# Wide cross-attention: maxima of 256 keys in step with the score tiles, part of the softmax sums added on VectorE, weighted sums one step behind

## The chip, the cores and the metric

One Trainium2 chip, all 8 cores, each with its own example of the batch and no traffic between cores. The time is device microseconds of the slowest core for one launch. The trace is that of core 1, the slowest in the profiled execution.

## The reference, cut to what matters

A network of four layers (attention, then a feed-forward part each) runs over 256 tokens of width 128 per core, with a context of 1601 rows of width 64. The change lies in one stage of layer 1, the second attention, from the tokens to the context, with 16 heads of width 32:

```python
q = jnp.einsum('bsc,hcd->bhsd', xn, wq)
k = jnp.einsum('btc,hcd->bhtd', yn, wk)
v = jnp.einsum('btc,hcd->bhtd', yn, wv)
a = jax.nn.softmax(jnp.einsum('bhsd,bhtd->bhst', q, k) * D ** (-0.5), axis=-1)
o = jnp.einsum('bhst,bhtd->bhsd', a, v)
o = o.transpose(0, 2, 1, 3).reshape(x.shape[0], x.shape[1], H * D)
x_out = x + o @ li1_w + li1_b
```

All of it is float32.

## The kernel before

`wide_cross` holds the stage. The 16 heads go in 8 pairs p; a head has 32 rows of the TensorE array, and pair p uses the 64 rows that pair p+1 leaves free. The 1601 keys make 13 tiles of 128 keys (the last has 65), taken two at a time in 7 steps T = 0 to 6. S is 256 queries, CH is 401 keys, KSTEPS is 7.

For a pair the kernel first finds each query's largest score, so that the exponentials stay in range. That is a separate set of products (`max_product`, L1707, queries on the output partitions), 8 items for a pair: 2 halves of the queries by 4 chunks of 401 keys, both heads in one item, in two PSUM banks. VectorE reduces an item to two columns of `mx` (`reduce`, L1856). After the eighth, VectorE's "cut" (L1870) takes the largest of the chunks with its sign turned, GpSimd splits it into two bf16 pieces (L1914, L1916), TensorE turns them into rows ("neg", L1732), and ScalarE copies these to SBUF (L1833).

A score step then makes transposed scores, keys on the partitions (L1755: two tiles by two heads), and adds the negated maxima to them by a product with ones (L1776). ScalarE takes the exponential of each head's bank (L1842) into `probs`, a ring of 4 steps. The "weigh" of a step multiplies the probabilities by the values (L1792) and by ones for the softmax's sums (L1798), in the two halves of PSUM bank 7. After a pair's seventh weigh ScalarE takes that bank out ("take", L1849), and later the "turn" multiplies by the output weights on TensorE (L1809, L1811), and VectorE divides by the sums and adds (L1878, L1884).

`wide_plan` writes the order down once, as a list of steps; each engine walks it and does its own part, in that order. The maxima of pair p+1 are made during the score steps of pair p: two items at T = 0 and at T = 3, one at T = 1, 2, 4, 5, none at T = 6. The cut of pair p+1 stands behind step 5, its neg behind step 6, then the last weigh and the take. The turn of pair p-1 stands in step 1 of pair p. Weigh T-1 stands behind the scores of T.

Scores, neg and the projections share a ring of three PSUM banks. A score step needs two, so its second bank is the one that the first exponential of the step before gives back. Maxima and turns share two pairs of banks. A score step with T = 0 moreover waits, ahead of all its products, until ScalarE has copied the pair's neg:

```python
wait_bank_reuse(pe, ("scores", p, T, 1))
if T == 0:
    wait_bank_free(pe, ("neg", p))
```

In the last pair, which has no maxima to make, products that nobody reads (L1761) stand in their place.

Of the kernel before, what the change touches and what calls it, by code (L numbers as in the profile page):

```python
# [20 lines left out]
P = 128  # L21
# [1568 lines left out]

KSTEPS = (KT + 1) // 2
PAIRS = H // 2
RINGS = 4
WCH = 4 * CH

# [9 lines left out]

def wide_plan():

    maxes = {(p, T): [] for p in range(-1, PAIRS) for T in range(KSTEPS)}
    for p in range(PAIRS - 1):  # L1610
# [9 lines left out]
    for i in range(8):  # L1620
        plan.append(("pair", "max", 0, i))
        plan += [("bank",) + e for e in ahead[2 * i:2 * i + 2 + (i == 7)]]
    plan += [("cut", 0), ("bank", "neg", 0)]
    for p in range(PAIRS):
        for T in range(KSTEPS):
            plan.append(("scores", p, T, tuple(maxes[p, T])))
            if p + 1 < PAIRS and T == 5:
                plan.append(("cut", p + 1))
            if T == 1 and p:
                plan.append(("pair", "turn", p - 1))  # L1630
            if T:
                plan.append(("weigh", p, T - 1))
            plan += [("bank",) + e for e in extra[p, T]]
        if p + 1 < PAIRS:
            plan.append(("bank", "neg", p + 1))
        plan += [("weigh", p, KSTEPS - 1), ("take", p)]
    plan.append(("pair", "turn", PAIRS - 1))
# [12 lines left out]

def wide_cross(nc, k, scale, ct, xt, wq, wk, wv, w1, xo):

    plan, banks, pairs = wide_plan()
    with ExitStack() as ctx:
        def sb(name, shape, dt=F32):
            return k.sb(name, shape, dt, ctx)

        qf, kf, v = sb("qf", [P, GT, S]), sb("kf", [P, GT, WCH]), sb("v", [P, KT, H * 32])
        pr = sb("probs", [P, RINGS, 2, 2 * S])  # L1660
        oc, rden = sb("oc", [P, 2, 2 * S]), sb("rden", [P, QT, 2])
        ones_f, ones_b, pick = sb("ones_f", [P, 32]), sb("ones_b", [P, P], BF16), sb("pick", [P, 2])
        mx, negm = sb("mx", [P, 2, 8, 2]), sb("negm", [P, 2, QT, 2])
        pc, nq = sb("max_pieces", [P, 2, QT, 4, 32], BF16), sb("neg_rows", [P, 2, S], BF16)
        bank_full, bank_free, pair_full, pair_free, pv_done, taken, placed, cut, rden_ready, summed_out, half_out, set_up = sems(
            nc, ctx, "bank_full", "bank_free", "pair_full", "pair_free", "pv_done", "taken", "placed", "cut",
            "rden_ready", "summed_out", "half_out", "set_up")
        obank, lbank = k.ps[:, 7, 0:S], k.ps[:, 7, S:2 * S]

# [20 lines left out]
        def rows(p, i):  # L1690
            at = 32 * (2 * (p % 2) + i)
            return slice(at, at + 32)
# [1 line left out]
        def column(p, T):  # L1694
            return p * KSTEPS + T

        def item(i):
            return P * (i // 4), min(CH * (i % 4), LC - CH)

        block = ctx.enter_context(nc.Block())  # L1700

        @block.tensor
        def _(pe):
            def max_product(of, i):
                tok, lo = item(of[2])
                r, n = rows(of[1], i), of[1] // 2
                return pe.matmul(two(of)[:, i, 0:CH], qf[r, n, tok:tok + P], kf[r, n, lo:lo + CH], start=True, stop=True)  # L1707

            for step in plan:
                kind = step[0]  # L1710
# [25 lines left out]
                elif kind == "pair" and step[1] == "max":  # L1736
                    of = step[1:]
                    if of[2] == 0:
                        wait_bank_free(pe, ("qproj", 0))
                    if of[2] < 4:  # L1740
                        wait_bank_free(pe, ("kproj", 0, of[2]))
                    wait_pair_reuse(pe, of)
                    max_product(of, 0)
                    max_product(of, 1).then_inc(pair_full, 1)
                elif kind == "scores":
                    p, T, items = step[1:]
                    n, tiles = p // 2, tiles_of(T)
# [4 lines left out]
                    for at, t in enumerate(tiles):  # L1752
                        m = rows_in(t)
                        for i in range(2):
                            pe.matmul(o[i][0:m, S * at:S * at + S], kf[rows(p, i), n, P * t:P * t + m], qf[rows(p, i), n, :],  # L1755
                                      start=(at == 0), stop=False)
                        if p == PAIRS - 1 and at == 0:
                            if T == 0:
                                wait_pair_reuse(pe, ("turn", p))
                            for j in range(2):  # L1760
                                pe.matmul(two(("turn", p))[:, j, 0:CH], qf[rows(p - 1, j), n, 0:P], kf[rows(p - 1, j), n, 0:CH],  # L1761
                                          start=True, stop=True)
                        if at < len(items):
                            of = items[at]
                            if of[2] == 0 and of[1] % 2 == 0:
                                if of[1] == 4:
                                    wait_bank_free(pe, ("qproj", 1))
                                wait_bank_free(pe, ("kproj", of[1] // 2, 3))
                            wait_pair_reuse(pe, of)
                            max_product(of, 0)  # L1770
                            max_product(of, 1).then_inc(pair_full, 1)
# [6 lines left out]
                elif kind == "weigh":  # L1778
# [15 lines left out]
                    for at, t in enumerate(tiles):  # L1794
                        m = rows_in(t)
                        for i in range(2):
                            c = 32 * (2 * i + at)
                            ins = pe.matmul(lbank[c:c + 32, :], ones_f[0:m, :], pr[0:m, ring, i, S * at:S * at + S],  # L1798
                                            start=False, stop=(2 * T + at >= KT - 2))
# [16 lines left out]
        def _(act):  # L1816
            for step in plan:
# [16 lines left out]
                elif kind == "scores":  # L1834
                    p, T = step[1], step[2]
                    s, m, wide = column(p, T), rows_in(2 * T), S * len(tiles_of(T))
                    if s >= RINGS:
                        act.wait_ge(pv_done, s - RINGS + 1)
                    for i in range(2):
# [12 lines left out]
        def _(dve):  # L1852
            def reduce(of):
                p, i = of[1], of[2]
                dve.wait_ge(pair_full, pairs[of] + 1)
                dve.tensor_reduce(mx[:, p % 2, i, :], two(of)[:, :, 0:CH], AX_X, ALU.max).then_inc(pair_free, 1)  # L1856

            for step in plan:
                kind = step[0]
# [4 lines left out]
                        reduce(of)  # L1864
                elif kind == "cut":
                    p = step[1]
                    dve.wait_ge(pair_free, pairs["max", p, 7] + 1)
                    if p >= 2:
                        dve.wait_ge(cut, 2 * p - 2)
                    dve.tensor_reduce(negm[:, p % 2, :, :], mx[:, p % 2, :, :].rearrange("p (q c) j -> p q j c", c=4), AX_X,  # L1870
                                      ALU.max, negate=True).then_inc(placed, 1)
                elif kind == "pair":
                    p, of = step[2], step[1:]
                    dve.wait_ge(pair_full, pairs[of] + 1)
# [808 lines left out]
```

## Time and profile before

| | |
|---|---|
| Median of 3 runs | 664.45 us (664.27 to 666.01) |
| The profiled execution | 664.86 us |
| Its span on core 1 | 663.1 us |
| Spans of the 8 cores | 653.9 to 663.1 us |
| Wide cross-attention on core 1 | about 250 to 424 us |
| Maxima of the first pair, with the projections | 252.3 to 269.4 us |
| Score steps of the eight pairs | from 269.41 us on |
| An ordinary pair (326.85 to 345.03) | 18.18 us |
| Mean granted TensorE clock, core 1 | 0.863 |

The profiled execution took 1.8 us more than its span, and 0.4 us more than the median.
### The profile page before, as it was taken

To read this page: it belongs to the slowest core of one execution; us is meant where nothing else is said; L and a number is where in the kernel's file an instruction comes from. 1 tells how busy PE (TensorE), PEld (TensorE's weight loads), DVE (VectorE), ACT (ScalarE), POOL (GpSimd) and SP (SyncE) were. 2 spreads that over 40 slices of the span, in tenths; PEclk is the share of its full clock that TensorE was granted. 3 is DMA by queue.
4 is the path that set the end of the run, shared out by engine and by line. 5 is a ranking of instruction groups with operands and counts; after the bars stand their busy time and mean duration, and the time that the engine had idled before them with its cause. 6 is when DMAs were issued, how large, how long until landed. Compare 5 with 4: busy or idle time off the path is not lost. (4 is left out here: it accounts for less than half of the span.)

```text
span 663.1 us, 11578 instructions; the slowest of 8 cores (653.9 to 663.1 us)
## 1 busy us (share of the span) xinstructions
PE 523.1 (79%) x4690; PEld 260.3 (39%) x4690; DVE 336.3 (51%) x634; ACT 274.0 (41%) x453; POOL 89.9 (14%) x173
## 2 busy tenths in 40 slices
PE   4299678988689779999899999776871656988854
PEld 2266322322256553454454555452441322232222
DVE  2344779970443553544444542243817247888144
ACT  3133036879022245544544434421231212577931
POOL 2420000000323450000000000114103020000012
PEclk9999659989785989999999989996585675799975
DMA  5390000000260000000000000006015400000000
GB/s 113 33 203 17 2 0 1 2 1 2 64 179 18 21 6 0 2 1 2 1 1 2 1 2 1 1 5 119 1 52 124 87 25 0 1 2 2 1 1 8
DMA packets 22162, 18.33 MB, mean 28 GB/s; under 512 B 7886, under 2 KB 18286, under 8 KB 22110
## 3 DMA queue, kind: packets, MB, share of 16 engines
q1 hardware_dynamic: 22014, 17.40, 12.6%
q8 instruction: 37, 0.61, 0.4%
q0 software_dynamic: 96, 0.20, 0.1%
q14 instruction: 15, 0.12, 0.1%
HBM read 10.12 MB, written 0.13 MB: 15 GB/s over the span
## 5 line engine op out<-in xcount | busy, mean ns | idle before, releaser
L1546 DVE TENSOR_REDUCE mx<-ps 128x2 f32<-128x802 f32 (+1 forms) x158 | 124.0, 829 | 27.6 <-PE ps L1457 26.7
L1514 ACT ACTIVATE probs<-ps 128x1024 f32<-128x1024 f32 (+1 forms) x104 | 101.5, 1041 | 23.7 <-PE ps L1445 23.4
L1856 DVE TENSOR_REDUCE mx<-ps 128x2 f32<-128x802 f32 x64 | 62.3, 991 | 78.6 <-PE ps L1707 78.6
L1842 ACT ACTIVATE probs<-ps 128x512 f32<-128x512 f32 (+1 forms) x112 | 57.3, 563 | 68.8 <-PE ps L1776 68.8
L1457 PE MATMUL ps<-kt,qs 64*128 64x401 bf16 x256 | 61.8, 402 | 20.4 <-DVE mx L1546 17.0
L1473 PE MATMUL ps<-probs,v 128*9 128x256 f32 (+1 forms) x832 | 67.6, 396 | 0.4 <-ACT probs L1514 0.4
L1755 PE MATMUL ps<-qf,kf 32*128 32x256 f32 (+1 forms) x416 | 60.3, 404 | 9.1 <-ACT probs L1842 6.2
L1707 PE MATMUL ps<-kf,qf 32*128 32x401 f32 x256 | 57.3, 542 | 0.0
L1445 PE MATMUL ps<-qs,kt 64*128 64x256 bf16 (+1 forms) x416 | 47.2, 286 | 11.3 <-ACT qs L1506 7.9
L1755 PEld LDWEIGHTS ps<-qf,kf 32*128 32x128 f32 (+1 forms) x416 | 34.9, 182 | 36.3 <-ACT probs L1842 23.1
L1457 PEld LDWEIGHTS ps<-kt,qs 64*128 64x128 bf16 x256 | 15.3, 97 | 74.3 <-DVE mx L1546 58.9
L111 PE MATMUL ps<-steady,identb 128*128 128x512 bf16 x92 | 28.5, 448 | 10.3 <-PEq L2361 4.6
L1792 PE MATMUL ps<-probs,v 128*32 128x256 f32 (+1 forms) x416 | 36.1, 396 | 0.0
L1798 PE MATMUL ps<-probs,ones_f 128*32 128x256 f32 (+1 forms) x416 | 34.8, 384 | 0.0
L1445 PEld LDWEIGHTS ps<-qs,kt 64*128 64x128 bf16 (+1 forms) x416 | 18.9, 99 | 34.3 <-ACT probs L1514 18.5
L814 ACT ACTIVATE probs<-ps 128x768 f32<-128x768 f32 (+1 forms) x16 | 14.6, 917 | 28.6 <-PE ps L731 16.8
L153 POOL TENSOR_TENSOR rstd<-var_eps,mhalf 128x1 f32<-128x1 f32 x26 | 14.4, 555 | 83.9 <-DVE var_eps L147 83.5
L1585 POOL CAST max_pieces<-negm 128x8 bf16<-128x8 f32 x8 | 1.5, 194 | 167.2 <-DVE negm L1551 167.2
L1707 PEld LDWEIGHTS ps<-kf,qf 32*128 32x128 f32 x256 | 20.6, 185 | 5.7 <-issue 3.6
L1473 PEld LDWEIGHTS ps<-probs,v 128*9 128x9 f32 (+1 forms) x832 | 12.9, 89 | 24.0 <-issue 17.9
L1500 ACT ACTIVATE v<-ps 128x432 f32<-128x432 f32 (+1 forms) x10 | 4.8, 482 | 40.9 <-PE ps L1422 40.9
L853 DVE RECIPROCAL rden<-ps 128x256 f32<-128x256 f32 x8 | 14.1, 1757 | 14.9 <-PE ps L774 14.9
(377 smaller groups left out, 768.5 us busy)
## 6 DMA issues: line engine op xcount, KB each, us to landing
kt<-k SPq DMA_DIRECT2D x12, 400.2 KB, 8.2
kt<-ones_rows SPq DMA_DIRECT2D x4, 400.2 KB, 5.2
li<-in_L_xattn_a_li_w SPq DMA_DIRECT2D x5, 256.0 KB, 4.0
ctx_s<-in_ctx_t SPq DMA_DIRECT2D x2, 400.2 KB, 5.1
qs<-q_pieces SPq DMA_DIRECT2D x9, 64.0 KB, 9.4
wq<-in_l_wq SPq DMA_DIRECT2D x2, 256.0 KB, 4.1
wk<-in_l_wk SPq DMA_DIRECT2D x2, 256.0 KB, 4.2
wv<-in_l_wv SPq DMA_DIRECT2D x2, 256.0 KB, 4.8
```

The lines of the kernel that those rows point to most:

```text
L111: pe.matmul(k.ps[:, bank, :], k.identb[:], k.steady[:], start=True, stop=True)
L1445: ins = pe.matmul(pair[0:m, j, S * i:S * i + S], kt[half, g, P * t:P * t + m], qs[half, g, :], start=True, stop=True)
L1457: ins = pe.matmul(bank(step, i)[:, 0:CH], qs[half, g, tok:tok + P], kt[half, g, lo:lo + CH], start=True, stop=True)
L1473: ins = pe.matmul(obank[32 * jj:32 * jj + 9, :], v[0:m, t, 9 * h:9 * h + 9], pr[0:m, u % 3, at:at + S], start=(t == 0), stop=(t == KT - 1))
L1514: act.activation(pr[0:m, u % 3, :], pair[0:m].rearrange("p a n -> p (a n)"), ACT.Exp, scale=scale).then_inc(s_free, 1)
L1546: dve.tensor_reduce(mx[:, n % 2, i0:i0 + count], src, AX_X, ALU.max).then_inc(freed(step), 1)
L1707: return pe.matmul(two(of)[:, i, 0:CH], qf[r, n, tok:tok + P], kf[r, n, lo:lo + CH], start=True, stop=True)
L1755: pe.matmul(o[i][0:m, S * at:S * at + S], kf[rows(p, i), n, P * t:P * t + m], qf[rows(p, i), n, :], start=(at == 0), stop=False)
L1792: ins = pe.matmul(obank[c:c + 32, :], v[0:m, t, 32 * h:32 * h + 32], pr[0:m, ring, i, S * at:S * at + S], start=(T == 0), stop=False)
L1798: ins = pe.matmul(lbank[c:c + 32, :], ones_f[0:m, :], pr[0:m, ring, i, S * at:S * at + S], start=False, stop=(2 * T + at >= KT - 2))
L1842: act.activation(pr[0:m, s % RINGS, i, 0:wide], bank(of)[0:m, 0:wide], ACT.Exp, scale=scale).then_inc(bank_free, 1)
L1856: dve.tensor_reduce(mx[:, p % 2, i, :], two(of)[:, :, 0:CH], AX_X, ALU.max).then_inc(pair_free, 1)
```

## The change

- A maxima item is now 512 keys of one half of the queries as two blocks of 256, four products; 7 items a pair, one in each score step, T = 6 too. The last item of a pair is thus made in its last step.
- The cut stands behind step 6, the turn of pair p-1 behind step 6 of pair p and its weigh, and neg directly behind the turn. The last weigh and the take of a pair move behind the score products of the next pair's first step.
- Steps 0, 1, 3 and 5 have no sum products. VectorE adds their probabilities (1024 columns of float32, both inputs in SBUF) into `acc`: three additions a pair, behind steps 2, 4 and 6. The last weigh has four more products, ones by `acc`.
- The ring of `probs` has five steps in place of four. A score step now waits for the maxima's banks ahead of its first product.

```diff
-RINGS = 4
+RINGS = 5
+ADDED = (1, 3, 5)
...
-        for i, T in enumerate((0, 0, 1, 2, 3, 3, 4, 5)):
-            maxes[p, T].append(("max", p + 1, i))
+    maxes = {(p, T): [("max", p + 1, T)] if p + 1 < PAIRS else [] for p in range(PAIRS) for T in range(KSTEPS)}
...
+    for T in range(KSTEPS):
+        plan.append(("pair", "max", 0, T))
+        plan += [("bank",) + e for e in ahead[17 * T // KSTEPS:17 * (T + 1) // KSTEPS]]
...
             plan.append(("scores", p, T, tuple(maxes[p, T])))
-            if p + 1 < PAIRS and T == 5:
+            if T == KSTEPS - 1 and p + 1 < PAIRS:
                 plan.append(("cut", p + 1))
-            if T == 1 and p:
-                plan.append(("pair", "turn", p - 1))
+            if T - 1 in ADDED:
+                plan.append(("add", p, T - 1))
             if T:
                 plan.append(("weigh", p, T - 1))
+            elif p:
+                plan += [("weigh", p - 1, KSTEPS - 1), ("take", p - 1)]
             plan += [("bank",) + e for e in extra[p, T]]
+        if p:
+            plan.append(("pair", "turn", p - 1))
         if p + 1 < PAIRS:
             plan.append(("bank", "neg", p + 1))
-        plan += [("weigh", p, KSTEPS - 1), ("take", p)]
...
+            def max_products(of, at):
+                tok, lo = item(of[2], at)
+                n = of[1] // 2
+                for i in range(2):
+                    r = rows(of[1], i)
+                    ins = pe.matmul(two(of)[:, i, S * at:S * at + S], qf[r, n, tok:tok + P], kf[r, n, lo:lo + S], start=True,
+                                    stop=True)
+                return ins
...
+                        wait_pair_reuse(pe, of)
+                    if p == PAIRS - 1 and T == 0:
+                        wait_pair_reuse(pe, ("turn", p))
+                    for at in range(2):
...
+                        for of in items:
+                            ins = max_products(of, at)
...
+                    if T == KSTEPS - 1:
+                        pe.wait_ge(added_up, ADDS * p + ADDS)
+                        for at in range(2):
+                            for i in range(2):
+                                c = 32 * (2 * i + at)
+                                ins = pe.matmul(lbank[c:c + 32, :], ones_f[:], acc[:, p % 2, i, S * at:S * at + S],
+                                                start=False, stop=True)
...
+                elif kind == "add":
+                    p, T = step[1], step[2]
+                    s = column(p, T)
+                    wait_bank_free(dve, ("scores", p, T, 1))
...
+                        dve.wait_ge(added_up, adds_for(p, T) - 1)
+                        old = acc[:, p % 2, :, :]
+                    dve.tensor_tensor(acc[:, p % 2, :, :], old, pr[:, s % RINGS, :, :], ALU.add).then_inc(added_up, 1)
```

## Rows read from the trace of the kernel before

**Rows 1.** The page: TensorE's granted clock in 40 equal slices, in tenths.

```profile
PEclk9999659989785989999999989996585675799975
```

**Rows 2.** Timeline, an ordinary step (T = 4 of pair 3) and the next one's start.

```profile
337.58 0.48 PE L1755 MATMUL ps<-qf,kf 32*128 32x256 f32 x2
...
338.86 0.64 PE L1792 MATMUL ps<-probs,v 128*32 128x256 f32 x8
...
339.02 1.09 ACT L1842 ACTIVATE probs<-ps 128x512 f32<-128x512 f32 x2 [1.14 <-PE ps L1776]
...
339.31 0.61 PE L1798 MATMUL ps<-probs,ones_f 128*32 128x256 f32 x8
...
339.86 0.48 PE L1755 MATMUL ps<-qf,kf 32*128 32x256 f32 x2
```

**Rows 3.** Timeline, a step with two maxima items (T = 3 of pair 3).

```profile
335.01 0.48 PE L1755 MATMUL ps<-qf,kf 32*128 32x256 f32 x2
...
336.57 0.64 PE L1792 MATMUL ps<-probs,v 128*32 128x256 f32 x8
```

**Rows 4.** Timeline, the first two steps of the last pair.

```profile
404.25 0.48 PE L1755 MATMUL ps<-qf,kf 32*128 32x256 f32 x2
...
406.34 0.48 PE L1755 MATMUL ps<-qf,kf 32*128 32x256 f32 x2 [0.74 <-ACT probs L1842]
```

**Rows 5.** Timeline, the starts of steps 0, 1 and 2 of pair 4.

```profile
345.03 0.48 PE L1755 MATMUL ps<-qf,kf 32*128 32x256 f32 x2
...
347.45 0.48 PE L1755 MATMUL ps<-qf,kf 32*128 32x256 f32 x2 [0.79 <-ACT probs L1842]
...
350.92 0.48 PE L1755 MATMUL ps<-qf,kf 32*128 32x256 f32 x2
```

**Rows 6.** Timeline, from the last maxima item to the cut, with step 6.

```profile
340.86 0.99 DVE L1856 TENSOR_REDUCE mx<-ps 128x2 f32<-128x802 f32 x1 [1.29 <-PE ps L1707]
...
341.89 0.17 DVE L1870 TENSOR_REDUCE negm<-mx 128x4 f32<-128x16 f32 x1
342.12 0.20 POOL L1914 CAST max_pieces<-negm 128x4 bf16<-128x4 f32 x1 [17.69 <-DVE negm L1870]
...
342.14 0.65 PE L1755 MATMUL ps<-qf,kf 32*65 32x256 f32 x4
342.40 0.22 POOL L1916 TENSOR_TENSOR max_pieces<-negm,max_pieces 128x4 bf16<-128x4 f32 x1
...
342.83 0.64 PE L1792 MATMUL ps<-probs,v 128*32 128x256 f32 x8
```

**Rows 7.** Timeline, the first pair's neg and first scores.

```profile
268.57 0.27 PE L1732 MATMUL ps<-identb,max_pieces 128*128 128x128 bf16 x2 [0.30 <-POOL max_pieces L1916]
...
269.41 0.48 PE L1755 MATMUL ps<-qf,kf 32*128 32x256 f32 x2 [0.57 <-ACT neg_rows L1833]
```

**Rows 8.** Groups of VectorE by line, other stages: busy, mean ns of one.

```profile
L845 DVE TENSOR_REDUCE mx<-ps 128x4 f32<-128x1024 f32 x8 | 9.5, 1222 | 9.3 <-PE ps L707 9.2
...
L1966 DVE TENSOR_TENSOR w_number<-w_number,w_power 128x1120 f32<-128x1120 f32 x1 | 1.3, 1325 | 0.0
```

**Rows 9.** Timelines of VectorE and GpSimd in other stages.

```profile
498.24 3.21 POOL L1156 TENSOR_TENSOR kf<-kf,k 128x1601 f32<-128x1601 f32 x1 [7.37 <-PEq L2303]
498.39 3.09 DVE L2315 TENSOR_TENSOR rp<-logits,rm 128x16 f32<-128x16 f32 x1
...
647.02 0.93 POOL L2185 TENSOR_TENSOR h<-silu,up 128x352 f32<-128x352 f32 x1 [1.92 <-ACT up L2132]
...
650.60 0.53 DVE L1966 TENSOR_TENSOR f_number<-f_number,f_power 128x352 f32<-128x352 f32 x1
...
650.81 1.09 POOL L2185 TENSOR_TENSOR h<-silu,up 128x352 f32<-128x352 f32 x1 [2.87 <-ACT up L2132]
```

**Rows 10.** Stretches: length, busy time of PE, PEld, DVE, ACT, POOL, granted clock.

```profile
385.90:389.30 3.40, 2.61 (x28) 1.80 (x26) 2.46 (x3) 2.05 (x4) 0.00 (x0) 1.00 0.00 0
389.30:392.70 3.40, 3.40 (x30) 1.86 (x31) 1.31 (x5) 0.12 (x1) 0.00 (x0) 0.50 0.00 0
```

More of the change, by code:

```diff
@@ L1626, in wide_plan @@
             plan.append(("scores", p, T, tuple(maxes[p, T])))
-            if p + 1 < PAIRS and T == 5:
+            if T == KSTEPS - 1 and p + 1 < PAIRS:
                 plan.append(("cut", p + 1))
-            if T == 1 and p:
-                plan.append(("pair", "turn", p - 1))
+            if T - 1 in ADDED:
+                plan.append(("add", p, T - 1))
             if T:
                 plan.append(("weigh", p, T - 1))
+            elif p:
+                plan += [("weigh", p - 1, KSTEPS - 1), ("take", p - 1)]
             plan += [("bank",) + e for e in extra[p, T]]
+        if p:
+            plan.append(("pair", "turn", p - 1))
         if p + 1 < PAIRS:
             plan.append(("bank", "neg", p + 1))
-        plan += [("weigh", p, KSTEPS - 1), ("take", p)]
-    plan.append(("pair", "turn", PAIRS - 1))
+    plan += [("weigh", PAIRS - 1, KSTEPS - 1), ("take", PAIRS - 1), ("pair", "turn", PAIRS - 1)]
     banks, pairs = {}, {}
@@ L1695, in column, with item, adds_for @@
             return p * KSTEPS + T
-        def item(i):
-            return P * (i // 4), min(CH * (i % 4), LC - CH)
+        def item(T, at):
+            i = 2 * T + at
+            return P * (i // KSTEPS), min(S * (i % KSTEPS), LC - S)
+        def adds_for(p, T):
+            return ADDS * p + sum(1 for a in ADDED if a <= max(T, 1))
         block = ctx.enter_context(nc.Block())
@@ L1703, in _ @@
         def _(pe):
[L1704 to L1707, printed above, removed]
+            def max_products(of, at):
[6 more added lines that the diff above has]
+                return ins
             for step in plan:
@@ L1751, in _ @@
                         wait_bank_free(pe, ("neg", p))
[L1752 to L1759, printed above, removed]
-                            for j in range(2):
[L1761 to L1771, printed above, removed]
@@ new lines, in _ @@
+                    for of in items:
+                        if of[2] == 0 and of[1] % 2 == 0:
+                            if of[1] == 4:
+                                wait_bank_free(pe, ("qproj", 1))
+                            wait_bank_free(pe, ("kproj", of[1] // 2, 3))
+                        wait_pair_reuse(pe, of)
+                    if p == PAIRS - 1 and T == 0:
+                        wait_pair_reuse(pe, ("turn", p))
+                    for at in range(2):
+                        if at < len(tiles):
+                            t = tiles[at]
+                            m = rows_in(t)
+                            for i in range(2):
+                                pe.matmul(o[i][0:m, S * at:S * at + S], kf[rows(p, i), n, P * t:P * t + m],
+                                          qf[rows(p, i), n, :], start=(at == 0), stop=False)
+                        for of in items:
+                            ins = max_products(of, at)
+                        if p == PAIRS - 1 and at < len(tiles):
+                            for j in range(2):
+                                r = rows(p - 1, j)
+                                pe.matmul(two(("turn", p))[:, j, 0:S], qf[r, n, 0:P], kf[r, n, 0:S], start=True, stop=True)
@@ L1772, in _ @@
+                    if items:
+                        ins.then_inc(pair_full, 1)
                     m, wide = rows_in(tiles[0]), len(tiles)
@@ L1793, in _ @@
                                             pr[0:m, ring, i, S * at:S * at + S], start=(T == 0), stop=False)
[L1794 to L1799, printed above, removed]
+                    if T != 0 and T not in ADDED:
+                        for at, t in enumerate(tiles):
+                            m = rows_in(t)
+                            for i in range(2):
+                                c = 32 * (2 * i + at)
+                                ins = pe.matmul(lbank[c:c + 32, :], ones_f[0:m, :], pr[0:m, ring, i, S * at:S * at + S],
+                                                start=False, stop=False)
+                    if T == KSTEPS - 1:
+                        pe.wait_ge(added_up, ADDS * p + ADDS)
+                        for at in range(2):
+                            for i in range(2):
+                                c = 32 * (2 * i + at)
+                                ins = pe.matmul(lbank[c:c + 32, :], ones_f[:], acc[:, p % 2, i, S * at:S * at + S],
+                                                start=False, stop=True)
                     ins.then_inc(pv_done, 1)
@@ L1838, in _ @@
                         act.wait_ge(pv_done, s - RINGS + 1)
+                        q, U = (s - RINGS) // KSTEPS, (s - RINGS) % KSTEPS
+                        if U == 0 or U in ADDED:
+                            act.wait_ge(added_up, adds_for(q, U))
                     for i in range(2):
```

35 lines of the change are left out of this document (18 added, 17 removed).

## The prediction

> **What bounds the kernel now.** I read the page's forty slices first: the change lies in slices 16 to 26, where the granted clock is full but for one slice [rows 1], so TensorE's products have their 2.4 GHz length there. Then I read the timeline of the stage pair by pair. What the reader is to see is that TensorE is packed. An ordinary step runs from 337.58 to 339.86, 2.28 us: scores and one maxima item take 1.28, the weigh takes 1.00, and the next step's first product follows at once [rows 2]. The exponentials take 1.09 of the 2.28 and VectorE one reduction of 0.99 [rows 2, 6], so neither is the bound. TensorE stands still in one place a pair: step 1 can't start until step 0's first exponential has given a PSUM bank back, and step 0 has no weigh to fill the time (0.79 us) [rows 5].
>
> But a second limit lies close under the first. From a step's start to its first exponential are 1.44 us (337.58 to 339.02), and one exponential is about 0.6 [rows 2]. So the next step can't start before some 2.05. The last pair's step 0 shows this chain alone: one item's worth of products, no weigh, and the next step starts 2.09 us later, released by the exponential [rows 4]. An ordinary step stands 0.19 above that floor. Whatever TensorE work is taken out beyond 0.19 a step is not gained.
>
> **The change, part by part.**
>
> *Sums.* A pass of four products 256 wide is 0.216 us: a weigh is 1.00 and has four of them and about 0.11 of change-over, and the two of the values take 0.45 with the start [rows 2]. A weigh without sums thus takes 1.00 - 0.43 = 0.57. A step with it would be 1.28 + 0.57 = 1.85, and so goes to the chain's 2.09. Each pair has such weighs in steps 1, 2, 4 (of T = 0, 1, 3) and 6 (of T = 5). The sums fall by 8 x 3 x 0.43 = 10.4 us of TensorE work, but steps 1, 2 and 4 give 0.19 each over an ordinary 2.28.
>
> *Maxima.* An item was two passes 401 wide for each head, now four of 256. In an ordinary step these run on rows that the scores leave free, and end no later than these: still 1.28. The steps with two items shrink from 1.56 to 1.28 [rows 2, 3]. Step 6 had no item; its scores take 0.69 [rows 6]. Now four passes, 0.86, plus 0.2 of loading and change-over as in a step, 1.07.
>
> *The last weigh.* It moves behind the next pair's first scores, where it fills the 0.79 us stall. With sums and the four products by `acc` it takes 1.00 + 0.43. Step 0: 1.28 + 1.43 = 2.71, against 2.42 now (345.03 to 347.45). Step 1 sheds the turn: it is 3.47 now, 2.09 afterwards [rows 5].
>
> *The cut and neg.* Here the change opens a wait. Now the maxima end in step 5, and all of step 6 (0.69) and its weigh hide the way through VectorE and GpSimd; the last weigh hides ScalarE's copy. Afterwards, from step 6's start: the item's products end and the reduction starts at about 1.18 (it is 1.00 now for the shorter item, 339.86 to 340.86); reducing 1024 elements takes 1.22 [rows 8]; the cut, 0.03 behind it, 0.17; GpSimd 0.06 later, 0.50 to the end of its second piece [rows 6]: 3.16. Neg 0.14 later, and from neg to the scores behind it 0.84, as in the first pair, where nothing hides it either [rows 7]: 4.14. TensorE's work in that time is 1.07 + 0.57 + the turn's 1.18 (3.47 - 2.29 in [rows 5]) = 2.82. So step 6 lasts 4.14 where it lasted 18.18 less the six others (2.42 + 3.47 + 2.28 + 2.56 + 2.28 + 2.28), 2.89.
>
> An ordinary pair: 2.71 + 2.09 + 2.09 + 2.28 + 2.09 + 2.28 + 4.14 = 17.68, against 18.18: 0.50 less. Six pairs: -3.0; three of them also project keys or queries, and the turn no longer stands in the longest of these steps: another -0.5, an estimate between 0 and -1. First pair: no turn before (18.18 - 1.18 = 17.00), no moved weigh after (17.68 - 0.62 = 17.06): +0.1. Its maxima ahead: eight items of 0.87 (two passes of 401/256 x 0.216, and 0.2) become seven of 1.07, +0.5, and the last reduction is 0.23 longer: +0.7. Last pair: no neg behind, but it gets the moved weigh and loses only 0.19 in the light steps: +0.1. Together -2.6.
>
> *The additions.* Not in the trace of before. The nearest row is 1120 columns, both inputs in SBUF, 1.325 us [rows 8], so 1.21 for 1024. Three a pair make 3.6; VectorE then has 7 x 1.22 + 3.6 + the turn's 1.3 + 0.2 = 13.7 us of some 18, and in order the reductions of steps 3 and 5 start up to 0.4 late, for which nothing waits. Hidden by itself. But the third addition stands directly behind the cut, just when GpSimd wants to read `negm`. What that costs, rows of other stages show: an operation of VectorE with two inputs in SBUF and 16 columns lasted 3.09, where 1120 columns take 1.33 [rows 8], and ended just when GpSimd's, begun 0.15 before it, had ended; and GpSimd's product of 352 columns took 1.09 where such an operation of VectorE was under way at its start, 0.93 where none was [rows 9]. So the one that starts first holds the other. VectorE goes from the cut to the next operation in about 0.03, GpSimd takes 0.06 to react [rows 6], so the addition starts first, at 2.63, and ends at 3.84; GpSimd's first piece ends at about 4.0, not 2.87: +1.13 for the chain, in all seven handovers, +7.9. Bounds: 0 (GpSimd first) and 1.21 each, 0 to 8.5. I take 1.13.
>
> The Trainium skill, "SBUF — State Buffer", section "Who interferes with whom", says that a VectorE instruction with two SBUF inputs contends with a GpSimd instruction that reads SBUF, and that the first to issue keeps the shared interface to its end. The trace agrees (3.09 us for 16 columns); by that rule the handover is 1.1 longer if the addition is first, and the sum is the same as by the rows.
>
> *Banks.* The last pair's step 0 now waits for the turn before last to leave its PSUM pair. VectorE does that turn behind the third addition, 1.34 us, until 5.2 from step 6's start; with the handover at 5.27 it costs nothing, at 4.14 it costs 1.1 once. The fifth ring slot covers the later weigh; no exponential waits.
>
> *The clock.* TensorE will stand at each handover from 2.82 to 5.27 but for neg, and just before that runs the turn, whose products are short. Now it stands 0.79 and then runs the turn in the next step. Behind one such place core 1 is granted 0.50, the 1.2 GHz level, for 3.4 us: from 385.9 to 389.3 it had waited for the exponential and run the turn, and the next stretch is packed and at half clock [rows 10]. It cost 1.6 us (at half clock 3.4 us of packed work do 1.7 us of it). Now that happens once in seven places; with a standstill three times as long I expect it at six of seven handovers. Part of a slow stretch may fall on waiting, so I price it at 1.3 (0 to 1.7): 6 x 1.3 - 1.6 = +6.2, bounds -1.6 and +10.3.
>
> **The sum.** 664.86 (span 663.1 and 1.8 around it) - 2.6 + 7.9 + 6.2 = 676.4; the execution profiled lay 0.4 above the median, so 676.
>
> **The rivals.**
>
> Held but not slowed (0.12): the additions hold GpSimd, the clock stays as now: 664.45 - 2.6 + 7.9 = 670. For it: six of seven such places pass now. Against: the wait grows from 0.8 to 2.5.
>
> GpSimd first (0.20): the pieces get through ahead of the addition. Then 664.45 - 2.6 + 1.1 = 663, and half-clock stretches at two to four handovers, where TensorE stands 1.3: +2 to +5, 663 to 668, middle 666. For it: 0.03 against 0.06 us is a small lead, and the addition has two more waits to pass. Decides: which of both starts first.
>
> Faster (0.13): the exponential's chain gives way, so that TensorE's passes count. If a light step took 1.85 and not 2.09, in 8 x 3 steps, that is -5.8; with GpSimd first and the clock kept the time is 664.45 - 2.6 - 5.8 + 1.1 = 657, with some slow stretches 657 to 662. It decides from first exponentials that start under 1.2 us behind their step. Against it: 2.09 where nothing but the exponential was awaited [rows 4].
>
> More than 683 (0.05): each handover draws two slow stretches, the second because the first pair steps behind it are light.
>
> **The numbers.** My forecast has 0.50, its own range is 671 to 682. What a measurement can tell from no change is 0.3%, 662.5 to 666.4. Faster: 0.11 of the fourth case and 0.03 of GpSimd first, 0.14. Same: 0.10 of GpSimd first, 0.02 of the faster case, 0.12. Slower: 0.74. The range 663 to 683 leaves out 0.14 below and 0.05 above.
>
> **What the trace would show.** Light steps (1, 2, 4) of 2.09 released by the exponential; if 1.85, the floor was wrong. Step 0 at 2.7. Additions of about 1.21. In seven places GpSimd's cast lasting about 1.2 or starting late, beside an addition; if it takes 0.20, the hold did not come. Step 6 of 5.3 us, TensorE waiting for neg's pieces and then for `neg_rows`; 4.1 without the hold. A granted clock in this stage clearly under 0.99, with half-clock stretches behind the handovers. The forecast fails if GpSimd reads first, or if the standstills don't cost the clock.

## The result, and the profile after

The changed kernel takes 691.6 us (four runs, 689.5 to 701.3), the kernel before beside it 665.2. The ratio is 1.039, 95% interval 1.035 to 1.043: slower, by twice what was forecast and outside the range. Some executions of any version are disturbed and longer, as the 701.3 here; ratios leave them out, medians don't.

The page of the profiled execution (692.7 us; slowest is core 0, span 690.9):

```profile
PEclk9999579988875999887888899986585585799975
...
L1950 POOL CAST max_pieces<-negm 128x4 bf16<-128x4 f32 x8 | 8.1, 1010 | 164.1 <-DVE negm L1894 164.1
...
L1907 DVE TENSOR_TENSOR probs_added<-probs_added,probs 128x1024 f32<-128x1024 f32 x16 | 19.5, 1216 | 6.1 <-ACT probs L1865 6.1
```

Two things stand in it that the page of before did not have. The clock, through the stage a row of nines with a single eight before [rows 1], reads 8878888999 there now. And GpSimd's cast takes 1.01 us in the mean, where it took 0.20 [rows 6].

The stage alone, from the first score to the last take, in stretches (length, busy PE, PEld, DVE, ACT, POOL, then the granted clock, the DMA share and GB/s). Core 2 of the kernel before, which kept its clock throughout:

```profile
266.79:417.59 150.80, 142.18 (x1730) 76.00 (x1730) 64.69 (x98) 69.54 (x136) 2.91 (x14) 1.00 0.01 2
```

Core 2 of the changed kernel, the whole stage and a handover (from step 6 of a pair to step 0 of the next, here pair 3 to 4) with what follows:

```profile
268.03:440.40 172.37, 152.94 (x1730) 80.87 (x1730) 96.45 (x115) 69.59 (x137) 9.41 (x14) 0.87 0.01 1
...
349.10:352.50 3.40, 2.69 (x34) 1.71 (x28) 2.51 (x4) 0.71 (x3) 0.91 (x1) 1.00 0.00 0
...
353.20:356.60 3.40, 2.88 (x22) 1.66 (x24) 1.11 (x4) 0.39 (x1) 0.00 (x0) 0.50 0.00 0
356.60:360.00 3.40, 3.40 (x24) 1.56 (x28) 0.82 (x1) 1.68 (x3) 0.00 (x0) 0.50 0.02 5
360.00:363.40 3.40, 3.21 (x49) 1.53 (x44) 1.72 (x2) 1.35 (x3) 0.00 (x0) 1.00 0.00 0
```

The stage grows by 21.6 us on this core; on the eight cores it is now 172.3 to 176.3. The clock falls at six or seven of the seven handovers of a core and stays at half for 6.8 us, at about one in four for 10.2, at two for 3.4: 44 to 55 us a core (the length times twice what the mean clock lacks of one). Before it was one stretch of 3.4 or none on seven of eight cores [rows 10]. Core 0, the slowest, has 173.8 us of stage; it also came to it 4.2 later and had 2.3 more behind it than core 1 before. A late start of that size is not the change's: in e4 below, which leaves the work ahead of the stage as it was, the cores come to it between 260.5 and 273.4.

The same handover in the timeline of core 2, from the start of step 6:

```profile
348.89 0.43 PE L1774 MATMUL ps<-qf,kf 32*65 32x256 f32 x2
...
350.08 1.23 DVE L1879 TENSOR_REDUCE mx<-ps 128x4 f32<-128x1024 f32 x1 [0.86 <-PE ps L1715]
...
351.34 0.18 DVE L1894 TENSOR_REDUCE negm<-mx 128x4 f32<-128x28 f32 x1
351.44 1.22 DVE L1907 TENSOR_TENSOR probs_added<-probs_added,probs 128x1024 f32<-128x1024 f32 x1
351.59 1.13 POOL L1950 CAST max_pieces<-negm 128x4 bf16<-128x4 f32 x1 [20.32 <-DVE negm L1894]
...
352.79 1.13 DVE L1920 SCALAR_TENSOR_TENSOR x<-ps,rden,x 128x128 f32<-128x128 f32 x4
352.80 0.22 POOL L1952 TENSOR_TENSOR max_pieces<-negm,max_pieces 128x4 bf16<-128x4 f32 x1
353.16 0.37 PE L1742 MATMUL ps<-identb,max_pieces 128*128 128x128 bf16 x2 [1.37 <-POOL max_pieces L1952]
...
354.06 0.79 PE L1774 MATMUL ps<-qf,kf 32*128 32x256 f32 x2 [0.52 <-ACT neg_rows L1853]
```

The reader is to see three things: the addition starts 0.15 ahead of the cast, and the cast ends 0.06 behind the addition; TensorE waits 1.37 for the pieces and 0.52 for the copied rows; and step 6 lasts 5.17 (348.89 to 354.06). At a core's first handover, which has no turn, the first wait is 2.56. The delay of the cast is called the hold below, and a light step is one whose weigh has no sum products (1, 2 and 4). Step 0 and a light step at full clock, the last pair's steps 0 and 1 on the same core:

```profile
422.83 0.48 PE L1774 MATMUL ps<-qf,kf 32*128 32x256 f32 x2 [0.63 <-DVE x L1920]
...
425.53 0.48 PE L1774 MATMUL ps<-qf,kf 32*128 32x256 f32 x2
...
427.64 0.48 PE L1774 MATMUL ps<-qf,kf 32*128 32x256 f32 x2 [0.19 <-ACT probs L1865]
```

Step 0 takes 2.70, step 1 2.11 and its successor is released by the exponential. Behind the handovers with a fallen clock the same two steps take 4.4 to 5.1 and 2.5 to 3.5 on this core.

### The profile page after: what moved, and what is told of

Read it like the earlier page. It is cut to its first block and busy times, and to the rows that moved or that the text cites. A ratio compares the mean times of both kernels' runs of the same rounds, so it can differ in the third digit from the quotient of the medians.

```text
span 690.9 us, 11705 instructions; the slowest of 8 cores (676.1 to 690.9 us)
## 1 busy us (share of the span) xinstructions
PE 542.8 (79%) x4714; PEld 271.9 (39%) x4714; DVE 368.9 (53%) x650; ACT 274.3 (40%) x453; POOL 96.3 (14%) x173
## 5 line engine op out<-in xcount | busy, mean ns | idle before, releaser
L1879 DVE TENSOR_REDUCE mx<-ps 128x4 f32<-128x1024 f32 x56 | 68.5, 1223 | 78.6 <-PE ps L1715 78.6
L1774 PE MATMUL ps<-qf,kf 32*128 32x256 f32 (+1 forms) x416 | 69.4, 454 | 9.2 <-ACT probs L1865 3.1
L1715 PE MATMUL ps<-kf,qf 32*128 32x256 f32 x448 | 72.4, 446 | 0.0
L1774 PEld LDWEIGHTS ps<-qf,kf 32*128 32x128 f32 (+1 forms) x416 | 40.6, 209 | 38.2 <-ACT probs L1865 20.4
L1715 PEld LDWEIGHTS ps<-kf,qf 32*128 32x128 f32 x448 | 43.3, 209 | 5.4 <-issue 2.9
L111 PE MATMUL ps<-steady,identb 128*128 128x512 bf16 x92 | 31.5, 486 | 10.3 <-PEq L2397 4.6
L1804 PE MATMUL ps<-probs,v 128*32 128x256 f32 (+1 forms) x416 | 39.3, 417 | 0.0
L1950 POOL CAST max_pieces<-negm 128x4 bf16<-128x4 f32 x8 | 8.1, 1010 | 164.1 <-DVE negm L1894 164.1
L1788 PE MATMUL ps<-neg_rows,ones_b 2*128 2x512 bf16 (+1 forms) x112 | 22.8, 396 | 0.0
L1907 DVE TENSOR_TENSOR probs_added<-probs_added,probs 128x1024 f32<-128x1024 f32 x16 | 19.5, 1216 | 6.1 <-ACT probs L1865 6.1
```

The lines of the kernel that those rows point to most:

```text
L111: pe.matmul(k.ps[:, bank, :], k.identb[:], k.steady[:], start=True, stop=True)
L1715: ins = pe.matmul(two(of)[:, i, S * at:S * at + S], qf[r, n, tok:tok + P], kf[r, n, lo:lo + S], start=True, stop=True)
L1788: pe.matmul(o[i][0:m, 0:S * wide].rearrange("p (a n) -> p a n", a=wide), ones_b[r, 0:m], shift, start=False, stop=True).then_inc(bank_full, 1)
L1879: dve.tensor_reduce(mx[:, p % 2, 2 * T:2 * T + 2, :].rearrange("p a i -> p i a"), two(of).rearrange("p i (a n) -> p i a n", n=S), AX_X, AL ...
```

## The experiments

Two causes are visible, the hold and the clock. I first took each away by itself.

**e1, the pieces first.**

```diff
+                        if T == 5 and p + 1 < PAIRS:
+                            dve.wait_ge(cut, 2 * p + 4)
```

> The changed kernel with one wait more: VectorE starts a pair's third addition only when GpSimd has finished both pieces. My theory (the addition holds GpSimd at the handover, and the standstill there costs the clock): the cast on GpSimd falls from about 1.1 us to 0.20, step 6 from 5.1 to about 4.1 us, seven times, so 7 us less, and some of the half-clock stretches shorten with the standstill: 678 to 685 us. Rival (the clock is lost because steps 1, 2 and 4 have less work): step 6 shortens all the same, but half-clock time stays at 44 to 54 us a core: 684 to 686. Rival (the cast is long for another reason): nothing changes, 691.

680.6 us, ratio 1.018 (1.010 to 1.026). The execution profiled was the longest of the four, 683.9. Core 2's timeline:

```profile
352.07 0.18 DVE L1894 TENSOR_REDUCE negm<-mx 128x4 f32<-128x28 f32 x1
...
352.32 0.20 POOL L1952 CAST max_pieces<-negm 128x4 bf16<-128x4 f32 x1 [20.39 <-DVE negm L1894]
352.60 0.21 POOL L1954 TENSOR_TENSOR max_pieces<-negm,max_pieces 128x4 bf16<-128x4 f32 x1
...
352.95 1.23 DVE L1909 TENSOR_TENSOR probs_added<-probs_added,probs 128x1024 f32<-128x1024 f32 x1 [0.69 <-POOL max_pieces L1954]
352.96 0.27 PE L1742 MATMUL ps<-identb,max_pieces 128*128 128x128 bf16 x2 [0.44 <-POOL max_pieces L1954]
...
353.75 0.79 PE L1774 MATMUL ps<-qf,kf 32*128 32x256 f32 x2 [0.52 <-ACT neg_rows L1853]
```

The cast is back at 0.20 and step 6 at 4.13, as reckoned (4.14). The rival on the cast falls. TensorE now stands 0.44 and 0.52, in place of 1.37 and 0.52. The shorter standstill costs the clock less often, 14 to 55 us at half clock a core, but the clock is still lost, and the range of 678 to 685 holds.

**e2, the handover filled**, the hold left as it is.

```diff
+                        if p:
+                            for _ in range(7):
+                                pe.matmul(bank(of), k.identb[:], k.steady[:], start=True, stop=True)
                         pe.wait_ge(cut, 2 * p + 2)
...
+                    if T == 0 and p:
+                        for _ in range(2):
+                            pe.matmul(o[0], k.identb[:], k.steady[:], start=True, stop=True)
                     if T == 0:
                         wait_bank_free(pe, ("neg", p))
```

> The changed kernel with filler products on TensorE at each of the seven handovers: seven of 512 columns ahead of the wait for the pieces, two ahead of the wait for the copied neg rows. GpSimd is held as before, so the handover keeps its 5.1 us. My theory (the standstill costs the clock): no half-clock stretches in the stage or one, steps 0 and 1 back at 2.7 and 2.1 us, 668 to 673 us. Rival (the light steps cost the clock): half-clock stretches stay, 688 or more. Rival (the clock is a matter of the whole chip and not of this place): no change, 691.

668.65 us, ratio 1.002 (0.999 to 1.005). Core 2's stage:

```profile
273.44:426.12 152.68, 146.05 (x1793) 77.96 (x1793) 96.45 (x115) 69.55 (x136) 9.40 (x14) 1.00 0.01 2
```

POOL is as busy as in the changed kernel (9.40), so the hold is there, and the light steps are as light. Only the standstill is filled, and the clock is 1.00, the stage 19.7 us shorter. No handover of any core has a slow stretch; one core has one of 3.4 us in its first pair, ahead of the first handover. The theory that light steps alone cost the clock falls here. This one row splits the loss: 1.9 us of the stage for the new order with its hold (150.8 to 152.7), 19.7 for the clock.

**e3, the additions alone** on the kernel before, and **e4, a version from the findings**. The plan of e4, against the kernel before (its additions are those of the change, with `ADDED = (1, 3)`):

```diff
             plan.append(("scores", p, T, tuple(maxes[p, T])))
+            if T == KSTEPS - 1 and p + 1 < PAIRS:
+                plan.append(("bank", "neg", p + 1))
...
             if T:
                 plan.append(("weigh", p, T - 1))
+            elif p:
+                plan += [("weigh", p - 1, KSTEPS - 1), ("take", p - 1)]
```

e3 against the kernel before, with the additions of the change:

```diff
+ADDED = (1, 3, 5)
...
+            if T - 1 in ADDED:
+                plan.append(("add", p, T - 1))
             if T:
                 plan.append(("weigh", p, T - 1))
```

> The kernel before with the additions alone: steps 0, 1, 3 and 5 without sum products, three additions a pair, the last weigh with four products more; maxima of 401 keys, cut, neg, turn, last weigh stay where they were. My theory: steps 2 and 4 go from 2.28 to 2.09, step 1 from 3.47 to about 3.0, the last step gains up to 0.5 by the added products and a late neg; about 0.3 us less a pair: 660 to 665 us, with the clock as in the kernel before. Rival (the light steps cost the clock, or VectorE becomes the bound): half-clock stretches in most pairs, 672 or more.

> A version from the findings: maxima of 401 keys and the cut behind step 5 as in the kernel before, additions for steps 0, 1 and 3 only (two a pair, none near the cut), neg directly behind the scores of step 6, the last weigh and take behind the next pair's first scores, the turn in step 1 as before. My theory: step 0 3.0, step 1 3.0, steps 2 and 4 2.1, step 3 2.56, step 5 2.28, step 6 1.95, 17.0 us a pair in place of 18.2 and no standstill above 0.3 us: 654 to 659 us, clock as in the kernel before or better. Rival (light steps cost the clock, whatever the handover): half-clock stretches, 662 or more.

e3: 664.1 us, ratio 0.994 (0.991 to 0.998). e4: 657.1 us, ratio 0.987 (0.983 to 0.990). Core 2's stage of e3, then of e4:

```profile
262.55:407.22 144.67, 134.35 (x1538) 71.02 (x1538) 92.33 (x122) 69.50 (x136) 2.91 (x14) 1.00 0.01 2
```

```profile
263.39:405.00 141.61, 137.34 (x1602) 73.75 (x1602) 82.41 (x114) 68.71 (x136) 2.91 (x14) 1.00 0.01 2
```

With the cut left behind step 5 the additions are worth 6.1 us of the stage, more than my 0.3 a pair: step 1 shed 0.43 (3.46 to 3.03), steps 2 and 4 0.19 each, and the last step gained 0.10, not 0.5. The cast stayed at 0.20: the cut is through before the third addition may start. In e3 one core (of eight) did lose its clock twice, behind step 0 of a pair and its wait of 0.8, the place where the kernel before loses it too. In e4 none did; its step 6 is 1.94, and an ordinary pair 16.97 to 17.08 us against the 17.0 expected.

**e5, the last weigh moved**, without additions, and **e6, the changed kernel without additions** (all sums on TensorE).

e5 against the kernel before:

```diff
                 plan.append(("weigh", p, T - 1))
+            elif p:
+                plan += [("weigh", p - 1, KSTEPS - 1), ("take", p - 1)]
```

> The kernel before with the last weigh and the take moved behind the next pair's first scores and neg directly behind the scores of step 6; no additions, maxima and cut as before. My theory: it fills the 0.79 us wait of step 0 (step 0 2.56, step 6 1.94, a pair 17.4 in place of 18.2) with every step at full work and no standstill: 656 to 660 us and no half-clock stretch in the stage. Rival (behind the moved weigh the next step's chain is late): 663 to 666.

e6 against the changed kernel:

```diff
-ADDED = (1, 3, 5)
+ADDED = ()
...
-                    if T != 0 and T not in ADDED:
+                    if True:
```

> The changed kernel without its additions: all seven sums on TensorE, no products by acc, five ring slots, maxima of 256 keys, late cut and moved weigh as in the changed kernel. Nothing holds GpSimd: cast 0.20, step 6 about 4.1, all other steps 2.28, a pair 17.8. TensorE stands about 0.9 us at a handover, in two parts. My theory (the length and number of the half-clock stretches come from the handover's standstill, and thin work behind it prolongs them): fewer than with the pieces first, 0 to 20 us at half clock a core, and stretches of 3.4 us: 662 to 670 us. Rival (the additions have no part in the clock): 25 to 50 us at half clock as with the pieces first, 675 to 682.

e5: 660.6 us, ratio 0.990 (0.986 to 0.994), stage 145.2 and clock 1.00 on all cores: the moved weigh alone is worth 5.6. Core 2 of e5:

```profile
271.46:416.66 145.20, 142.07 (x1730) 76.39 (x1730) 64.68 (x98) 67.96 (x137) 2.90 (x14) 1.00 0.01 2
```

e6: 672.7 us, ratio 1.008 (1.005 to 1.010). Core 6 of e6, the stage and one slow stretch:

```profile
271.14:432.39 161.25, 152.56 (x1922) 83.29 (x1922) 70.08 (x90) 69.02 (x137) 2.91 (x14) 0.93 0.01 2
290.40:300.60 10.20, 10.20 (x64) 5.15 (x64) 2.45 (x2) 2.77 (x5) 0.00 (x0) 0.50 0.01 2
```

e6 is e5 with the new maxima, their late cut and the turn behind step 6, so these together are a loss whoever adds the sums. The time lies between my 662 to 670 and the rival's 675 to 682, and my expectation of 3.4 us for the slow stretches missed: without any light step they last 6.8 and 10.2 here, one or two a core (one core has another of 3.4 in its first pair).

**e7, pieces first and filled** (two and two products); **e11, the same and the last pair's unread products from step 1 on**, so that its step 0 needn't wait for VectorE's turn.

e7 is the wait of e1 with the fillers of e2, `range(2)` at both places. e11 adds to it:

```diff
-                    if p == PAIRS - 1 and T == 0:
+                    if p == PAIRS - 1 and T == 1:
                         wait_pair_reuse(pe, ("turn", p))
...
-                        if p == PAIRS - 1 and at < len(tiles):
+                        if p == PAIRS - 1 and T and at < len(tiles):
```

> The changed kernel with the wait for the pieces ahead of the third addition and two and two filler products at the handover. My theory: the two causes are separate and add up: hold gone (step 6 4.1), clock kept (no half-clock stretch), stage 145 to 146 us, 659 to 663 us. Rival (a handover of 4.1 us costs the clock even when filled): half-clock stretches, 668 or more.

> The changed kernel with the pieces first, the handovers filled (two and two), and the last pair's products that nobody reads starting in step 1, so that its step 0 no longer waits for VectorE's turn. That wait made step 6 of pair 6 5.95 us instead of 4.0 and was followed by the only half-clock stretch. My theory: step 6 of pair 6 4.0, no half-clock stretch, stage 145.6, 4 to 5 us less than without this: 660 to 663 us. Rival (the stretch comes from elsewhere): 665 to 667.

e7: 666.9 us, ratio 1.002 (0.999 to 1.005), where 659 to 663 was expected. e11: 662.5 us, ratio 0.993 (0.989 to 0.998). The stage of e7's core 4, the only one with its clock kept, and of e11's core 0:

```profile
269.84:417.41 147.57, 138.36 (x1751) 73.98 (x1758) 96.62 (x115) 69.59 (x137) 2.94 (x14) 1.00 0.01 2
```

```profile
274.88:420.49 145.61, 138.96 (x1750) 73.85 (x1750) 96.61 (x115) 69.58 (x137) 2.92 (x14) 1.00 0.01 2
```

In e7 step 6 of pair 6 lasted 5.95, the others 4.01, and seven of eight cores lost the clock just there: 150.5 to 150.8 us. With that wait gone the stage is 145.6 on seven cores. The prediction had this wait ("at 4.14 it costs 1.1 once"); with the pieces first it was 1.9, as the addition also starts later, and it costs a slow stretch on top. In e8 below, where VectorE starts its operation at once, it was 1.03 (5.16 for 4.13).

**e8, the third addition replaced by a reduction of one input.**

```diff
-                    dve.tensor_tensor(acc[:, p % 2, :, :], old, pr[:, s % RINGS, :, :], ALU.add).then_inc(added_up, 1)
+                    if T == 5:
+                        dve.tensor_reduce(scratch[:, p % 2, :], pr[:, s % RINGS, :, :], AX_X, ALU.max).then_inc(added_up, 1)
+                    else:
+                        dve.tensor_tensor(acc[:, p % 2, :, :], old, pr[:, s % RINGS, :, :], ALU.add).then_inc(added_up, 1)
```

> The changed kernel with the third addition of each pair replaced by a maximum over the same 1024 columns of step 5's probabilities, into a scratch tile: VectorE is busy as long at the same place, but reads one input from SBUF. It leaves step 5 out of the sums. My theory (the second input in SBUF holds GpSimd): cast 0.20, step 6 about 4.1. Rival (any VectorE operation of that length beside it, or the late signal, makes the cast long): cast about 1.1, step 6 5.1.

This kernel leaves step 5 out of the softmax's sums. One run, 680.1 us. Core 2:

```profile
286.45 0.18 DVE L1895 TENSOR_REDUCE negm<-mx 128x4 f32<-128x28 f32 x1
286.55 1.21 DVE L1909 TENSOR_REDUCE scratch<-probs 128x2 f32<-128x1024 f32 x1
286.70 0.20 POOL L1954 CAST max_pieces<-negm 128x4 bf16<-128x4 f32 x1 [16.29 <-DVE negm L1895]
```

Same place, same length, same lead of 0.15, and the cast takes 0.20. The reduction lacks two things that the addition has: the second input from SBUF, and 1024 columns written to it. That the writing does not hold GpSimd is shown by the changed kernel's own timeline above: at 352.79 VectorE starts the turn's products, which read PSUM, one tile of SBUF and one number a row, and write 128 columns to SBUF in 0.35 us each, and GpSimd's second piece, begun 0.01 later, takes its 0.22. So the hold hangs on the second input from SBUF. The Trainium skill, "SBUF — State Buffer", section "Who interferes with whom", says that a VectorE instruction with two SBUF inputs contends with a GpSimd instruction that reads SBUF. The trace agrees: the cast takes 1.13 us beside two inputs and 0.20 beside one.

**The standstill and the clock, side by side.** A core has five handovers that are alike, behind pairs 1 to 5, so eight cores have 40. TensorE stands 1.89 us at each in the changed kernel, and the clock fell at 40 of 40. It stands 0.96 in e1 and e8: 21 and 17 of 40. It stands 0.52 in e6: none of 40. Core 2 of e6, step 0 of pair 3:

```profile
328.99 0.48 PE L1774 MATMUL ps<-qf,kf 32*128 32x256 f32 x2 [0.52 <-ACT neg_rows L1846]
```

In the kernel before, the wait of 0.79 in step 0, with the turn behind it, had a slow stretch at 8 of 56 places. Fillers in the standstill, with everything else as changed, gave none (e2). The steps of e6 are also fuller than those of e1, so between these two the standstill and the light work beside it are not parted. Nor is the length of the wait all that counts: in e6 the first handover, 1.7 us without a turn, cost the clock on 3 of 8 cores, the last, 1.25 us, on all 8.

**e9 and e10: what sets the length of the slow stretches.** e9 puts the last weigh back behind neg; e10 adds three filler products between step 0's scores and the last weigh.

```diff
-            elif p:
-                plan += [("weigh", p - 1, KSTEPS - 1), ("take", p - 1)]
...
             plan.append(("bank", "neg", p + 1))
-    plan += [("weigh", PAIRS - 1, KSTEPS - 1), ("take", PAIRS - 1), ("pair", "turn", PAIRS - 1)]
+        plan += [("weigh", p, KSTEPS - 1), ("take", p)]
```

```diff
+                    if T == KSTEPS - 1 and p + 1 < PAIRS:
+                        of = ("scores", p + 1, 0, 1)
+                        spare = (banks[of] + 1) % 3
+                        pe.wait_ge(bank_free, banks[of] - 1)
+                        for _ in range(3):
+                            pe.matmul(k.ps[:, spare, :], k.identb[:], k.steady[:], start=True, stop=True)
```

> The changed kernel with its last weigh and take back directly behind neg, as in the kernel before; maxima, late cut, additions as changed. The hold stays (cast about 1.1). The last weigh now covers ScalarE's copy of neg, but step 0 has nothing behind its scores again: step 6 about 5.9, step 0 2.1 at full clock, together 8.0 (5.1 and 2.7 as changed). If the half-clock stretches of 6.8 and 10.2 us come from what lies right behind the standstill, the scores of step 0 at full work should shorten them to 3.4, 20 to 27 us a core, about 682; if the standstill before them sets their length, 44 to 54 us and 690 to 694.

> The changed kernel with three filler products of 512 columns behind each handover, between step 0's scores and the last weigh, where TensorE works already; the standstill itself is as changed. If thin work behind the standstill (the last weigh has 65 rows and half the columns) keeps the clock down, most stretches are 3.4 us long instead of 6.8 or 10.2, 20 to 30 us a core, 680 to 686. If not, 44 to 54 us at half clock and 694 to 698 for the added 0.65 to 1.3 us each.

e9: 695.4 us in one run. Cores 0 and 1, which set this time, were granted 0.81 for stretches of up to 61 us, ahead of the stage and in it, and say nothing of the change. On the other six the stretches at half clock last 3.4, 6.8 or 10.2 us. Core 3 had 27 us of them, the other five 44, and a stage of 172.5 to 173.0. Core 3:

```profile
274.96:441.03 166.07, 145.15 (x1730) 77.85 (x1730) 96.44 (x115) 69.60 (x136) 9.38 (x14) 0.92 0.01 2
```

The last weigh covers ScalarE's copy, so TensorE stands 1.37 us at a handover and not 1.89: e9 changes the standstill as well as what lies behind it.

e10: 693.0 us in one run. Core 3, the stage:

```profile
269.16:442.81 173.65, 153.78 (x1751) 79.74 (x1751) 96.43 (x115) 69.59 (x137) 9.38 (x14) 0.90 0.01 1
```

Full-width work behind the standstill shortened the time at half clock from 44 to 55 us a core to 31 to 34, but the stretches are still 6.8 for the most part, and the fillers cost what they gave back. There are also fewer of them, five on five of the cores. So both theories hold in part and neither settles the length. e9 does not tell them apart: core 3 fits the first (20 to 27 us), the other five the second (44 to 54).

**e12, four additions** with the early cut.

e12 against e4:

```diff
-ADDED = (1, 3)
+ADDED = (1, 2, 3, 4)
...
                         dve.wait_ge(added_up, adds_for(p, T) - 1)
+                        if T == 4 and p + 1 < PAIRS:
+                            dve.wait_ge(cut, 2 * p + 4)
```

> The version with the early cut with additions for steps 0 to 4 (four a pair, the fourth behind the cut but after GpSimd's pieces). Steps 1 to 5 all have weighs without sums. My theory: 0.14 less in step 3 and 0.19 in step 5, 16.65 us a pair, stage about 139, clock kept: 654 to 656 us. Rival (VectorE, 14.3 of 16.6 us, becomes the bound, or the lighter steps cost the clock): 658 or more.

654.6 us, ratio 0.981 (0.973 to 0.990). Its stage is no shorter than e4's:

```profile
260.58:402.19 141.61, 131.41 (x1474) 68.98 (x1474) 100.56 (x130) 69.31 (x137) 2.92 (x14) 1.00 0.01 2
```

Steps 3 and 5 gave 0.14 and 0.17 (0.14 and 0.19 expected), and step 6 took them back, 2.45 in place of 1.94 in most pairs: its reductions run behind the additions, so the cut comes 0.4 behind step 6's start and no longer 0.25 ahead of it. TensorE stands 0.49 ahead of neg, which needs the pieces and a bank from the step's first exponential; both come late. The stage was expected at 139, so that the time fell into the expected 654 to 656 is luck. The two versions can't be told apart; both beat both kernels.

## Why the prediction was wrong

The direction was right; the size was not, and the range did not hold the time.

- *The chain floor*: right. Light steps of 2.09 to 2.11, released by the exponential, 0.19 under the ordinary 2.28.
- *Step 0 with the moved weigh, the maxima in the shadow of the scores, the addition*: 2.70 for 2.71, ordinary steps still 2.28, 1.216 for 1.21.
- *The hold*: right in place and cause (e1, e8), a little too dear: 5.06 to 5.17 for step 6 where 5.27 was reckoned, 0.93 to 1.04 us a handover and not 1.13, about 6.9 in all for the 7.9.
- *All without the clock*: reckoned 664.9 - 2.6 + 7.9 = 670.2; the kernel with the clock kept (e2) takes 668.65. The two are nearer than the terms behind them: +5.3 was reckoned, and e2 is 2.5 over the kernel before as it ran beside it (666.1). In the stage +4.6 was reckoned (0.7 lies ahead of it) and 1.9 measured (150.8 to 152.7). Of the 2.7 between, the hold was too dear by 1.0, the fillers end step 6 up to 0.2 earlier, 0.7 in all, and the three pairs that also project gave 1.3 more than ordinary pairs where 0.5 was reckoned (pair 2 takes 20.15 in e11 and took 21.25 before).
- *The clock*: this step failed, in its size. The text said "I price it at 1.3 (0 to 1.7)" for each of six handovers, +6.2 in all. The place and the count were right, six or seven of seven. But a slow stretch mostly lasts 6.8 us or more here, and costs 3.3: 19.7 us for six of them on core 2. The 3.4 us and the 1.6 us of before were taken from places with a standstill of 0.8 us and carried over to one of 1.9 (the prediction reckoned some 2.5). The upper bound came from one stretch a handover; that the clock stays down for a second was only in the last rival, at 0.05, and priced from 683 without being worked out. That rival is the one that came, with two stretches' length behind most handovers; its reason, the light steps of the first pair steps, is not shown, as e6 has stretches of 6.8 and 10.2 without a light step. Against e2, the changed kernel is 23 us slower; of the 15.6 us by which the sum missed, the stage's clock makes 12 to 16 (19.7 to 23.6 less 1.6, less the 6.2 foreseen).
- *The last pair's wait*: foreseen as nothing with the hold, and it was (step 6 of pair 6 5.17).

Of the rivals, "held but not slowed" is e2, 668.65 for its 670. "GpSimd first" is e1: it was to give 663 to 668, and gave 680.6, because the price of the clock was too low there too; two to four slow handovers a core were expected and two to seven came. "Faster" fell with the floor of 2.09.

What stays open: why the clock stays down for 6.8 or 10.2 us behind these handovers and came back after 3.4 in the kernel before. Filling the standstill prevents it, filling behind it shortens it, the additions are not needed for it (e6), and in e6 TensorE was busy for all of 10.2 us and the clock stayed at half (290.4 to 300.6).

## What to carry to other kernels

Before work is moved from the bound engine to an idle one, look for the dependency chain right under it: here 10.4 us of TensorE work less gave no more than 0.19 us in a step, or 0.43 in the step that has the turn (e3). When a late producer opens a standstill on TensorE, price the clock behind it from a kernel with a standstill of that length, and leave the upper bound open if none is there; one handover of 5 us cost 3.3 us after it. Move consumers late, as here the last weigh (5.6 us of the stage), but leave producers early; and keep two-input VectorE operations away from the moment when GpSimd has to read.

## What the runs showed of the hardware

- A GpSimd cast of 4 columns took 1.13 us beside a VectorE addition of two SBUF inputs begun 0.15 earlier, 0.20 beside a reduction of one input in the same place.
- VectorE's next operation starts about 0.10 behind the start of the 0.18 us cut, so before its end, and GpSimd's 0.25 behind it: the race is lost by 0.15 us, not by the 0.03 that I had reckoned.
- TensorE's granted clock fell to 0.50 behind standstills of 1.9 us and more at 53 of 56 handovers, behind 0.96 us at 21 and 17 of 40 (e1, e8), behind 0.52 us at none of 40 (e6). It stayed there while the engine was busy for all of 356.6 to 360.0, and in e6 for all of 290.4 to 300.6.
- With seven and two products of 512 columns in these standstills it stayed at 1.00 at all 56 handovers (e2).
- A GpSimd operation on 4 columns begun 0.01 behind a VectorE product with one input from PSUM, one from SBUF and 128 columns written to SBUF took its usual 0.22 us.
- In e9 two cores of one die were granted 0.81, beside stretches of 0.50, while the other two of that die were not.
